# DLRM tower with pair features: each tile's embedding split into three bf16 parts in two pieces, with compares and outer products in other half-steps

## The chip, the cores and the metric

The kernel runs on one core of one Trainium2 chip. The metric is the device time of one execution in microseconds (us). The kernel before takes 898.69 us (median of 3 runs, 897.97 to 899.65).

## The reference, cut to what matters

2048 samples each look up 39 embedding rows of 16 floats. Two layers of a compressed interaction network follow, then a small MLP:

```python
e = jnp.stack([tbl_0[ids[:, 0]], ..., tbl_38[ids[:, 38]]], axis=1)      # (2048, 39, 16)
x0 = h = e
for W in (W0, W1):                       # 128 x 39*39, then 128 x 39*128
    Wr = W[:, :, 0].reshape(128, 39, Hk)
    h = jnp.einsum('bfd,bqd,hfq->bhd', x0, h, Wr)
    outs.append(h)
z = jnp.sum(jnp.concatenate(outs, axis=1), axis=2)                      # (2048, 256)
h = jnp.concatenate([z, dense_ctx], axis=1)                             # (2048, 272)
h = relu(h @ W_top1 + b_top1); h = relu(h @ W_top2 + b_top2); y = h @ W_top3
```

## The kernel before, in words

The batch is cut into 16 tiles of 128 samples. Each engine (TensorE, VectorE, ScalarE, GpSimd, SyncE) has its own instruction list, written out in order; semaphores tie the lists together. TensorE, VectorE and ScalarE all walk the same double loop: `for n in range(NT + 1)` and in it `for h in range(2 * STEPS)`, 28 half-steps. The main work of half-step h of tile n is one selection matmul on TensorE (`select`, L817 or L809, into one of three `ring` banks of PSUM), one square on ScalarE (`square`, L412, ring to Z), and every second half-step a rounding of two squares on VectorE (`high`, L616) with the remainder of the two before (`low`, L624). TensorE multiplies them with the first layer's weights four half-steps later (`layer1`, L836 to L838, three matmuls of 512 columns; L828 and L834 for the short rest rows). `layer1` waits for `low`, `high` waits for the squares, and a square waits for its selection.

All else is side work, hung on fixed half-steps by tables at the head of the file. What the change touches:

- **The gather.** GpSimd gathers the rows of 26 or 31 large tables of tile t, one indirect DMA each (L397), into `X[:, t % 2]`. It waits for `part_l`, so it starts on tile t when tile t-2 has been split.
- **The split.** Tile n+1's features X (128 x 496 floats; 416 for tiles 1 and 2) are cut during tile n into three bf16 parts, stored in X3. Four instructions do it in turn: `first_part` (ScalarE, L428), `first_rest` (VectorE, L631), `second_part` (ScalarE, L434), `last_part` (VectorE, L636). The first two hang on half-step 20, the last two on 22 (`SPLIT_AT`); for tile 1 on 22 and 23 (`FIRST_SPLIT_AT`). Tile 0 is split ahead of the loop, in two parts of 320 and 96 elements.
- **The compares.** Eight small tables are looked up on the chip by a one-hot product. `build` (VectorE, L652, `BUILD_AT`) makes it with eight compares for each half of the tables, `one_hot` (TensorE, L852) multiplies at half-steps 8 and 21, and `copy_small` (ScalarE, L447) copies the result to X3. For tiles below 3, five more tables go the same way (`copy_extra` L440, `build_extra` L666). `convert` (VectorE, L646) at half-step 22 turns the next ids into int16.
- **The transposes.** `turn_x` (TensorE, L844) at half-steps 24 and 26 transposes X3 for the next tile's selections. The first waits for `part_l`, the last of the split. `drain_xt` (ScalarE, L452) copies it out.
- **The outer products of the second layer.** For tile n-1, 16 groups of 8 samples, `outer` (TensorE, three matmuls of 320 columns, L883 to L885), each drained by `drain_g` (ScalarE, L472). `G_AT` gives their half-steps. They read XB, which SyncE fills in four quarters of eight DMAs each (`spread`, L350). Quarter 2 waits until outer 3 is done and serves outers 8 to 11; quarter 3 waits for outer 7 and serves outers 12 to 15.

On ScalarE the order inside a half-step is: square, copies of the one-hot, split, drain of H, `drain_xt`, `drain_g`. On VectorE: low, high, remainders of H and x1, split, compares, `convert`. On TensorE: select, layer1, one-hot, `turn_x`, outer.

Of the kernel before, what the change touches and what calls it, by code (L numbers as in the profile page):

```python
# [17 lines left out]
NT = B // P  # L18
# [35 lines left out]
FIRST_PARTS = ((0, 20), (20, NCORE))  # L54
# [8 lines left out]
X1_B_AT, X1_A_AT = 2, 14  # L63
OH_AT = (8, 21)
XT_AT = (24, 26)
SPLIT_AT = (20, 22)
FIRST_SPLIT_AT = (22, 23)
HT_AT = (4, 6, 7, 9)
G_AT = (10, 11, 12, 13, 14, 15, 16, 17, 18, 19, 20, 21, 22, 23, 25, 27)
L2_AT = (7, 7, 7, 6, 6, 6)  # L70
BUILD_AT = ((0, 1, 2, 3, 4, 4, 5, 5), (11, 12, 13, 16, 17, 18, 18, 19))
CONVERT_AT = 22
LEAD_CONVERT_AT, LEAD_BUILD_AT = 14, (6, 6, 7, 8, 8, 9, 10, 10)
H_AT = (5, 8, 12, 15)
# [32 lines left out]
def dlrm(nc, ids, sids, xids, tables, tsm, tsx, iota, sel, ident, w0a, w0b, comb, w1t, wt1, b1, wt2, b2, wt3, denset, y):  # L107
    ctx = ExitStack()
    with ctx:
# [174 lines left out]
            return own - 16 * FIRST_PARTS[0][1] if t % 2 == 0 else own  # L284

        def parts(t):
            return FIRST_PARTS if t == 0 else ((0, picked(t)),)

        def part_no(t, k):

            return k if t == 0 else t + 1

        def split_at(n):
            return FIRST_SPLIT_AT if n == 0 else SPLIT_AT

# [93 lines left out]
        @block.gpsimd  # L391
        def _(pool):
            pool.wait_ge(idx_ready, 16)
            for t in range(NT):
                at_least(pool, part_l, t if t >= 2 else 0)
                for f in range(picked(t)):
                    nc.gpsimd.indirect_dma_start(  # L397
                        out=X[:, t % 2, f * D:(f + 1) * D], out_offset=None, in_=tables[f],
                        in_offset=bass.IndirectOffsetOnAxis(ap=idx[:, t, f:f + 1], axis=0),
                    ).then_inc(gathered_first if t == 0 and f < FIRST_PARTS[0][1] else gathered[t % 2], 16)  # L400

        @block.scalar
        def _(act):
# [14 lines left out]
                A(H[:, :, DG * c:DG * c + DG], acc[c % 2][:, :].rearrange("p (b d) -> p b d", d=DG),  # L418
                  ACT.Copy).then_inc(h_drained, 1)

            def first_part(t, k=0):
                f0, f1 = parts(t)[k]
                if k < len(parts(t)) - 1:
                    act.wait_ge(gathered_first, 16 * f1)
                else:
                    act.wait_ge(gathered[t % 2], gathered_by(t))
                at_least(act, xt_filled, 2 * t)
                A(X3[:, :, 0, f0:f1], X[:, t % 2, f0 * D:f1 * D].rearrange("p (f d) -> p d f", d=D),  # L428
                  ACT.Copy).then_inc(part_h, 1)

            def second_part(t, k=0):
                f0, f1 = parts(t)[k]
                act.wait_ge(part_r, part_no(t, k) + 1)
                A(X3[:, :, 1, f0:f1], X[:, t % 2, f0 * D:f1 * D].rearrange("p (f d) -> p d f", d=D),  # L434
                  ACT.Copy).then_inc(part_m, 1)
# [119 lines left out]
            for n in range(NT + 1):  # L555
                t = n - 1
                for h in range(2 * STEPS):
                    if n < NT and h % 14 != 1:
                        square(STEPS * n + h // 2, h % 2)
                    if 1 <= n <= NT and h == X1_B_AT:  # L560
                        high_x1(t, 1)
                    if n < NT and h == X1_A_AT:
                        high_x1(n, 0)
                    if n + 1 < NT and h in OH_AT:
                        copy_small(n + 1, OH_AT.index(h))
                        if n + 1 < LEAD and h == OH_AT[1]:
                            copy_extra(n + 1)
                    if n + 1 < NT and h == split_at(n)[0]:
                        first_part(n + 1)
                    if n + 1 < NT and h == split_at(n)[1]:  # L570
                        second_part(n + 1)
                    if n == 0 and h == PREPARE_AT:
                        prepare_mlp()
                    for c in range(CH):
                        if n < NT and h == 2 * H_AT[c] + 1:
                            drain_h(n, c)
                        if 1 <= n <= NT and h == 2 * H_AT[c] + 1 - 2 * STEPS:
                            drain_h(t, c)
                    if 2 <= n and h == 1:
                        out1(t - 1)  # L580
                    if 2 <= n and h == len(L2_AT) - 1:
                        out2(t - 1)
                    if 1 <= n <= NT and h in ht_at(n):
                        high_ht(t, ht_at(n).index(h))
                    if n + 1 < NT and h in XT_AT:
                        drain_xt(n + 1, XT_AT.index(h))
                    if n == NT - 1 and h in MLP_INPUT_AT:
                        k = MLP_INPUT_AT.index(h)
                        if k < 2:
                            high_w(k)  # L590
                        elif k == 2:
                            mlp_input(0)
                        else:
                            dense_input(0)
                    for g in range(NG):
                        if 1 <= n and h == g_at(n)[g]:
                            drain_g(t, g)
                    if n == NT and h == L2_LAST_AT[-1]:
                        out1(t)
                        out2(t)  # L600
                    if n == NT and mlp_at(h):
                        mlp(*mlp_at(h))
# [4 lines left out]
        def _(dve):  # L607
# [16 lines left out]
                    TT(ZL[:, slots(g), :], Z[:, zslots(g), :], ZH[:, slots(g), :].bitcast(F32),  # L624
                       ALU.subtract).then_inc(zl_done, 1)

            def first_rest(t, k=0):
                f0, f1 = parts(t)[k]
                dve.wait_ge(part_h, part_no(t, k) + 1)
                x = X[:, t % 2, f0 * D:f1 * D].rearrange("p (f d) -> p d f", d=D)  # L630
                TT(x, x, X3[:, :, 0, f0:f1], ALU.subtract).then_inc(part_r, 1)  # L631

            def last_part(t, k=0):
                f0, f1 = parts(t)[k]
                dve.wait_ge(part_m, part_no(t, k) + 1)
                TT(X3[:, :, 2, f0:f1], X[:, t % 2, f0 * D:f1 * D].rearrange("p (f d) -> p d f", d=D),  # L636
                   X3[:, :, 1, f0:f1], ALU.subtract).then_inc(part_l, 1)
# [113 lines left out]
            for n in range(NT + 1):  # L751
                t = n - 1
                for h in range(2 * STEPS):
                    g = STEPS * n + h // 2
                    if h % 2 == 0 and 1 <= g <= STEPS * NT:
                        low(g - 1)
                    if h % 2 == 0 and n < NT:
                        high(g)
                    if 1 <= n <= NT and h == X1_B_AT:
                        low_x1(t, 1)  # L760
                    if n < NT and h == X1_A_AT:
                        low_x1(n, 0)
                    if 1 <= n <= NT and h in ht_at(n):
                        low_ht(t, ht_at(n).index(h))
                    if n + 1 < NT and h == split_at(n)[0]:
                        first_rest(n + 1)
                    if n + 1 < NT and h == split_at(n)[1]:
                        last_part(n + 1)
                    for half in range(2):
                        for j in range(KT):  # L770
                            if n + 1 < NT and h == BUILD_AT[half][j]:
                                build(n + 1, half, j)
                    for t_extra in range(2, LEAD):
                        if n == t_extra - 2 and h == LEAD_CONVERT_AT:
                            convert_extra(t_extra)
                        for j in range(KT):
                            if n == t_extra - 1 and h == LEAD_BUILD_AT[j]:
                                build_extra(t_extra, j)
                    if n + 2 < NT and h == CONVERT_AT:
                        dve.wait_ge(oh_built, 2 * KT * (n + 2))  # L780
                        convert(n + 2)
                    if n == 0 and h == PREPARE_AT:
                        prepare_mlp()
                    if n == NT - 1 and h - 1 in MLP_INPUT_AT:
                        k = MLP_INPUT_AT.index(h - 1)
                        if k < 2:
                            low_w(k)
                        elif k == 2:
                            mlp_input(0)
                        else:  # L790
                            dense_input(0)
                    if n == NT and mlp_at(h):
                        mlp(*mlp_at(h))
# [4 lines left out]
        def _(pe):  # L798
# [123 lines left out]
            def side(n, h):  # L922
# [25 lines left out]
                if n + 1 < NT and h in XT_AT:  # L948
                    if h == XT_AT[0]:
                        pe.wait_ge(oh_copied, 2 * n + 4)  # L950
                        pe.wait_ge(ohx_copied, min(n + 2, LEAD))
                        pe.wait_ge(part_l, n + 3)
                    else:
                        pe.wait_ge(xt_drained, 2 * n + 3)
                    turn_x(n + 1, XT_AT.index(h))
# [126 lines left out]
```

## Time and profile before

| | us |
|---|---|
| median of 3 runs | 898.69 |
| the profiled execution | 897.31 |
| its span, first to last instruction | 895.5 |
| TensorE matmul busy | 806.6 (90%) |
| VectorE busy | 595.1 (66%) |
| ScalarE busy | 525.6 (59%) |
| GpSimd busy | 542.8 (61%) |

The granted clock of TensorE was 0.979 over the span. Busy time is summed over instructions of an engine; an engine is idle while it waits for a semaphore. In the rows further down a bracket such as `[0.86 <-DVE X L636]` says that the engine stood idle 0.86 us before this instruction, and that an instruction of VectorE that wrote X at line 636 released it.

### The profile page before, as it was taken

What the parts mean: (1) busy time and instruction counts of PE and PEld (TensorE: products, weight loads), DVE (VectorE), ACT (ScalarE), POOL (GpSimd) and SP (SyncE); (2) the same over time, 40 slices, a digit from 0 to 9 for tenths busy, and PEclk for the clock granted to TensorE, in tenths of its full rate; (3) what the DMA queues carried; (4) which work ended last, traced back from release to release, by engine and by line L of the source; (5) the groups of instructions that cost most, each with busy time, mean ns of one, the idle gap of its engine ahead of it and who ended that gap; (6) DMA issues with size and microseconds to landing.
All of it is one profiled execution on the core that took longest, in us unless ns stands there. A gap on an engine that the chain in (4) does not pass through costs nothing.

```text
span 895.5 us, 15615 instructions
## 1 busy us (share of the span) xinstructions
PE 806.6 (90%) x5830; PEld 651.1 (73%) x5830; DVE 595.1 (66%) x917; ACT 525.6 (59%) x1031; POOL 542.8 (61%) x485
## 2 busy tenths in 40 slices
PE   0338799999999999999999999999999999999998
PEld 0315468788787878786878787887878787878785
DVE  2658796767777676767685867677777767573311
ACT  3224665666657575747575756666665757574644
POOL 6778777777777777777777767676767400000000
PEclk9759999999999999999999999999999999999999
DMA  9420112120111111111111121211111101000000
GB/s 222 141 54 14 37 21 46 16 50 13 29 34 29 36 29 37 29 38 26 40 24 44 19 47 17 49 14 36 28 29 33 28 6 47 18 16 20 20 1 0
DMA packets 37417, 32.17 MB, mean 36 GB/s; under 512 B 17131, under 2 KB 33787, under 8 KB 37214
## 3 DMA queue, kind: packets, MB, share of 16 engines
q1 hardware_dynamic: 21950, 27.20, 10.6%
q0 software_dynamic: 15392, 3.97, 5.2%
q8 instruction: 46, 0.75, 0.4%
q14 instruction: 29, 0.24, 0.1%
HBM read 20.61 MB, written 0.01 MB: 23 GB/s over the span
## 4 chain that ended last, share of the span: by engine, by line
PE 66%; DVE 12%; ACT 8%; DMA 5%; SPq 4%; issue 4%; DVEq 0%; ACTq 0%
PE side_b L889 14%; PE acc L836 7%; PE acc L838 7%; PE acc L837 7%; PE ring L817 6%; SPq L350 4%; ACT Z L412 3%; DVE ZL L624 3%; DVE OH L652 3%; PE side_c L852 2%; DMA G<-comb 2%; DMA XB<-X 2%; PE side_a L883 2%; DVE ZH L616 2%; PE side_c L844 2%
## 5 line engine op out<-in xcount | busy, mean ns | idle before, releaser
L397 POOL DMA_INDIRECT X<-tbl,idx x481 | 542.6, 1128 | 163.1 <-issue 144.8
L412 ACT ACTIVATE Z<-ring 128x512 f32<-128x512 f32 (+1 forms) x416 | 248.2, 599 | 107.8 <-PE ring L817 49.4
L616 DVE CAST ZH<-Z 128x1024 fp32r<-128x1024 f32 x192 | 134.6, 701 | 165.1 <-ACT Z L412 163.3
L624 DVE TENSOR_TENSOR ZL<-Z,ZH 128x1024 fp32r<-128x1024 f32 x192 | 233.9, 1218 | 1.3
L836 PE MATMUL acc<-ZH,W0H 128*128 128x512 f32 x384 | 221.5, 577 | 10.4 <-DVE ZL L624 10.3
L889 PEld LDWEIGHTS side_b<-G,W 128*128 128x128 f32 x1248 | 153.6, 192 | 7.3
L817 PE MATMUL ring<-XT,SEL 117*128 117x512 bf16 x384 | 155.1, 406 | 0.0
L889 PE MATMUL side_b<-G,W 128*128 128x128 f32 x1248 | 154.1, 275 | 0.0
L838 PE MATMUL acc<-ZH,W0L 128*128 128x512 f32 x384 | 152.1, 396 | 0.0
L837 PE MATMUL acc<-ZL,W0H 128*128 128x512 f32 x384 | 151.5, 395 | 0.0
L836 PEld LDWEIGHTS acc<-ZH,W0H 128*128 128x128 f32 x384 | 75.8, 198 | 23.2 <-DVE ZL L624 20.7
L838 PEld LDWEIGHTS acc<-ZH,W0L 128*128 128x128 f32 x384 | 72.5, 189 | 17.4
L837 PEld LDWEIGHTS acc<-ZL,W0H 128*128 128x128 f32 x384 | 73.7, 192 | 14.8
L652 DVE TENSOR_SCALAR OH<-idxs,IOTA 125x512 bf16<-125x512 int16 x256 | 81.4, 365 | 0.1
L472 ACT ACTIVATE G<-side_a 128x320 f32<-128x320 f32 x128 | 56.6, 442 | 39.5 <-PE side_a L885 39.1
L472 ACT ACTIVATE G<-side_b 128x320 f32<-128x320 f32 x128 | 56.2, 439 | 11.4 <-PE side_b L885 10.1
L817 PEld LDWEIGHTS ring<-XT,SEL 117*128 117x128 bf16 x384 | 37.8, 99 | 27.4 <-issue 5.4
L883 PE MATMUL side_a<-XB,HTH 128*128 128x320 f32 x128 | 42.6, 333 | 8.5 <-DMA XB<-X 7.4
L452 ACT ACTIVATE XT<-side_c 117x1024 bf16<-117x1024 bf16 x31 | 31.8, 1025 | 26.3 <-PE side_c L844 26.3
L844 PE MATMUL side_c<-IDB,X 128*117 128x128 bf16 x248 | 19.9, 225 | 26.8 <-DVE X L636 26.8
L883 PE MATMUL side_b<-XB,HTH 128*128 128x320 f32 x128 | 43.9, 343 | 0.0
L844 PEld LDWEIGHTS side_c<-IDB,X 128*117 128x117 bf16 x248 | 18.0, 137 | 35.3 <-issue 33.2
(127 smaller groups left out, 1068.4 us busy)
## 6 DMA issues: line engine op xcount, KB each, us to landing
XB<-X SPq DMA_DIRECT2D x512, 20.0 KB
idxb<-sids SPq DMA_DIRECT2D x16, 512.0 KB, 3.9
X<-tbl,idx POOLq DMA_INDIRECT x481, 6.7
W<-w1t SPq DMA_DIRECT2D x1, 2496.0 KB, 13.8
idxb_extra<-xids SPq DMA_DIRECT2D x1, 960.0 KB, 18.9
G<-sel SPq DMA_DIRECT2D x1, 526.5 KB
G<-w0a SPq DMA_DIRECT2D x1, 512.0 KB, 11.9
G<-w0b SPq DMA_DIRECT2D x1, 512.0 KB, 14.0
```

Source lines behind the costliest of these rows:

```text
L397: nc.gpsimd.indirect_dma_start(out=X[:, t % 2, f * D:(f + 1) * D], out_offset=None, in_=tables[f], in_offset=bass.IndirectOffsetOnAxis(ap= ...
L412: A(Z[0:rows, zslots(g).start + k, :], ring[u % BANKS][0:rows, :], ACT.Square).then_inc(z_done, 1)
L472: A(G[:, :, NB * g:NB * g + NB], g_bank(g)[:, 0:FX * NB].rearrange("p (b f) -> p f b", b=NB), ACT.Copy).then_inc(g_drained, 1)
L616: nc.vector.tensor_copy(ZH[:, slots(g), :], Z[:, zslots(g), :]).then_inc(zh_done, 1)
L624: TT(ZL[:, slots(g), :], Z[:, zslots(g), :], ZH[:, slots(g), :].bitcast(F32), ALU.subtract).then_inc(zl_done, 1)
L652: nc.vector.tensor_scalar(OH[0:VR, j, :, :].rearrange("p s b -> p (s b)"), idxs[0:VR, half * OH_HALF * P:(half + 1) * OH_HALF * P], IOTA[0 ...
L817: MM(ring[u % BANKS][:, :], SEL[:, j, :], XT[:, n % 2, :, DG * c:DG * c + DG], start=True, stop=True).then_inc(sums_filled, 1)
L836: MM(out, W0H[:, j, :], ZH[:, z, :], start=False, stop=False)
L837: MM(out, W0H[:, j, :], ZL[:, z, :], start=False, stop=False)
L838: last = MM(out, W0L[:, j, :], ZH[:, z, :], start=False, stop=(r % 3 == 0 and k == 1))
L883: MM(out, HTH[:, g, :], XB[:, :, g % HG, 0, :], start=True, stop=False)
L889: last = MM(B_BANK[:, 0:P], W1[:, f, :], G[:, f, :], start=(f == 0), stop=(f == F - 1))
```

## The change

The split of every tile is cut in two pieces: features 0 to 15 (256 elements) and the rest (240 elements, or 160 for tiles 1 and 2). Each of the four instructions becomes two. From tile 3 on (n of 2 or more) they hang on these half-steps: `first_part` and `first_rest` on 18 and 19, `second_part` on 20 and 21, `last_part` on 21 and 22. For tiles 1 and 2: `first_part` and `first_rest` on 20 and 21, both `second_part` on 22, both `last_part` on 23. Since ScalarE runs `copy_small` ahead of the split inside a half-step, the piece on 21 comes behind the copies of the one-hot. `convert` stays on 22.

The compares of the second half of the tables move from half-steps 11, 12, 13, 16, 17, 18, 18, 19 to 10, 10, 11, 12, 13, 13, 15, 15. Outers 5 to 13 move one half-step later; half-step 15 loses its outer and half-step 24 gets one, behind `turn_x`. The semaphore counts follow.

```diff
-SPLIT_AT = (20, 22)
-FIRST_SPLIT_AT = (22, 23)
+SPLIT_FROM, LATE_SPLIT_FROM = 18, 20
 HT_AT = (4, 6, 7, 9)
-G_AT = (10, 11, 12, 13, 14, 15, 16, 17, 18, 19, 20, 21, 22, 23, 25, 27)
+G_AT = (10, 11, 12, 13, 14, 16, 17, 18, 19, 20, 21, 22, 23, 24, 25, 27)
-BUILD_AT = ((0, 1, 2, 3, 4, 4, 5, 5), (11, 12, 13, 16, 17, 18, 18, 19))
+BUILD_AT = ((0, 1, 2, 3, 4, 4, 5, 5), (10, 10, 11, 12, 13, 13, 15, 15))
...
         def parts(t):
-            return FIRST_PARTS if t == 0 else ((0, picked(t)),)
+            return FIRST_PARTS if t == 0 else ((0, 16), (16, picked(t)))
         def part_no(t, k):
-            return k if t == 0 else t + 1
+            return 2 * t + k
         def split_at(n):
-            return FIRST_SPLIT_AT if n == 0 else SPLIT_AT
+            return LATE_SPLIT_FROM if n < 2 else SPLIT_FROM
...
-                at_least(pool, part_l, t if t >= 2 else 0)
+                at_least(pool, part_l, 2 * t - 2)
...                                              # ScalarE's loop
-                    if n + 1 < NT and h == split_at(n)[0]:
-                        first_part(n + 1)
-                    if n + 1 < NT and h == split_at(n)[1]:
-                        second_part(n + 1)
+                    for k in range(2):
+                        if n + 1 < NT and h == split_at(n) + k:
+                            first_part(n + 1, k)
+                        if n + 1 < NT and h == split_at(n) + 2 + (k if n >= 2 else 0):
+                            second_part(n + 1, k)
...                                              # VectorE's loop
+                    for k in range(2):
+                        if n + 1 < NT and h == split_at(n) + k:
+                            first_rest(n + 1, k)
+                        if n + 1 < NT and h == split_at(n) + 3 + (k if n >= 2 else 0):
+                            last_part(n + 1, k)
...                                              # TensorE, ahead of turn_x
-                        pe.wait_ge(part_l, n + 3)
+                        pe.wait_ge(part_l, 2 * n + 4)
```

## Rows read from the trace of the kernel before

**Rows 1.** The page, parts 1 and 5: engines busy; the selection matmuls
```profile
PE 806.6 (90%) x5830; PEld 651.1 (73%) x5830; DVE 595.1 (66%) x917; ACT 525.6 (59%) x1031; POOL 542.8 (61%) x485
...
L817 PE MATMUL ring<-XT,SEL 117*128 117x512 bf16 x384 | 155.1, 406 | 0.0
```

**Rows 2.** The waits: who waited for whom, us in total, times, longest
```profile
PE side_c L844 <- DVE X L636: 26.8, 16, 12.9
...
POOL X L397 <- DVE X L636: 15.1, 5, 3.9
PE acc L836 <- DVE ZL L624: 10.3, 20, 2.9
...
PE side_a L883 <- DMA XB<-X: 7.4, 9, 1.3
```

**Rows 3.** Timeline (start, length, engine, line, what): first transposes at n=0, 1 and 7
```profile
95.75 0.46 PE L844 MATMUL side_c<-IDB,X 128*117 128x128 bf16 x5 [3.42 <-DVE X L636]
...
139.87 0.63 PE L844 MATMUL side_c<-IDB,X 128*117 128x128 bf16 x8 [0.54 <-DVE X L636]
...
425.22 0.63 PE L844 MATMUL side_c<-IDB,X 128*117 128x128 bf16 x8 [0.86 <-DVE X L636]
```

**Rows 4.** Timeline of ScalarE and VectorE, half-steps 21 to 23 of n=7
```profile
420.13 0.42 ACT L447 ACTIVATE X<-side_c 128x192 bf16<-128x192 f32 x1 [0.32 <-PE side_c L852]
...
421.53 1.11 ACT L434 ACTIVATE X<-X 128x496 bf16<-128x496 f32 x1
422.54 0.42 ACT L472 ACTIVATE G<-side_a 128x320 f32<-128x320 f32 x1
422.86 0.58 ACT L412 ACTIVATE Z<-ring 128x512 f32<-128x512 f32 x1
...
423.48 0.70 DVE L616 CAST ZH<-Z 128x1024 fp32r<-128x1024 f32 x1 [0.86 <-ACT Z L412]
424.09 0.98 DVE L636 TENSOR_TENSOR X<-X 128x496 bf16<-128x496 f32 x1
```

**Rows 5.** Timeline of ScalarE and VectorE: tile 0's second piece, 96 elements
```profile
55.60 0.36 ACT L434 ACTIVATE X<-X 128x96 bf16<-128x96 f32 x1 [0.73 <-DVE X L631]
...
56.00 0.32 DVE L636 TENSOR_TENSOR X<-X 128x96 bf16<-128x96 f32 x1 [0.43 <-ACT X L434]
```

**Rows 6.** The chain of waits, 400 to 480 us: start, length, what
```profile
407.98 0.51 SPq L350
...
412.32 3.11 DMA XB<-X
...
462.00 0.51 SPq L350
...
466.34 3.35 DMA XB<-X
```

**Rows 7.** Timeline of ScalarE and VectorE, the split's end at n=1
```profile
136.46 0.93 ACT L434 ACTIVATE X<-X 128x416 bf16<-128x416 f32 x1
...
138.85 0.87 DVE L636 TENSOR_TENSOR X<-X 128x416 bf16<-128x416 f32 x1
139.63 0.68 DVE L646 CAST idxs<-idxb 128x1024 int16<-128x1024 int32 x1
```

**Rows 8.** Timeline: one outer (n=7), then half-steps 13 to 16 of n=8
```profile
413.14 0.31 PE L883 MATMUL side_b<-XB,HTH 128*128 128x320 f32 x1
...
413.59 0.41 PE L817 MATMUL ring<-XT,SEL 117*128 117x512 bf16 x1
...
456.30 0.61 DVE L652 TENSOR_SCALAR OH<-idxs,IOTA 125x512 bf16<-125x512 int16 x2
456.82 1.22 DVE L624 TENSOR_TENSOR ZL<-Z,ZH 128x1024 fp32r<-128x1024 f32 x1
459.02 0.60 PE L836 MATMUL acc<-ZH,W0H 128*128 128x512 f32 x1
```

More of the change, by code:

```diff
@@ L419, in drain_h, with first_part @@
                   ACT.Copy).then_inc(h_drained, 1)
-            def first_part(t, k=0):
+            def first_part(t, k):
                 f0, f1 = parts(t)[k]
-                if k < len(parts(t)) - 1:
+                if t == 0 and k == 0:
                     act.wait_ge(gathered_first, 16 * f1)
@@ L429, in first_part, with second_part @@
                   ACT.Copy).then_inc(part_h, 1)
-            def second_part(t, k=0):
+            def second_part(t, k):
                 f0, f1 = parts(t)[k]
@@ L625, in low, with first_rest @@
                        ALU.subtract).then_inc(zl_done, 1)
-            def first_rest(t, k=0):
+            def first_rest(t, k):
                 f0, f1 = parts(t)[k]
@@ L631, in first_rest, with last_part @@
                 TT(x, x, X3[:, :, 0, f0:f1], ALU.subtract).then_inc(part_r, 1)
-            def last_part(t, k=0):
+            def last_part(t, k):
                 f0, f1 = parts(t)[k]
@@ L764, in _ @@
                         low_ht(t, ht_at(n).index(h))
[L765 to L768, printed above, removed]
+                    for k in range(2):
[3 more added lines that the diff above has]
+                            last_part(n + 1, k)
                     for half in range(2):
```

## The prediction

> **What bounds the kernel now.** I read the engines' busy shares first. TensorE is busy 806.6 of 895.5 us [rows 1], so the time can fall only by stalls of TensorE that go away. The table of waits says which there are: three kinds matter inside the tile loop [rows 2]. The transpose `turn_x` waits for the last instruction of the split, 26.8 us in 16 waits; `layer1` waits for the remainders ZL, 10.3 us in 20; the outer products wait for the DMAs into XB, 7.4 us in 9. The first of these is what most of the edits touch, so I took it apart tile by tile. The longest of its waits, 12.9 us, is tile 0, ahead of the loop. Tile 1 has 3.42 and tile 2 has 0.54 [rows 3]. What is left, 26.8 - 12.9 - 3.4 - 0.5 = 10.0 us, belongs to the 13 tiles 3 to 15, 0.77 us each; a typical one is 0.86 [rows 3].
>
> Then the timeline ahead of that typical wait [rows 4]. TensorE was ready for the transpose at 425.22 - 0.86 = 424.36. The chain that made it late runs through both other engines in program order: the copy of the one-hot at 420.13, some squares and drains, the second part at 421.53, which keeps ScalarE until 422.54, one more drain, the square of half-step 23 at 422.86, VectorE's rounding at 423.48, which waited 0.86 for that square, and the last part, 424.09 to 425.07. Two instructions of the split itself stand in it, 1.11 and 0.98 us long. So the stall is not a lack of engine time: it is the position and the length of the split.
>
> **The split from tile 3 on, the main term.** A piece has 240 or 256 elements, where the trace has 496 and 96. The second part takes 1.11 us at 496 [rows 4] and 0.36 at 96 [rows 5], a slope of 0.75/400 = 1.88 ns an element: 0.63 us for the 240 of the second piece, with 0.18 us that does not shrink. The last part takes 0.98 and 0.32 us, 1.65 ns an element: 0.56 us, with 0.16 fixed. After the change the chain from the one-hot's copy holds the second piece only: the first pieces hang on half-steps 18 to 20, ahead of the one-hot's copy, and there are as many squares and drains in it as before (the drains are those of outers 10 and 11 instead of 11 and 12). So ScalarE reaches the square 1.11 - 0.63 = 0.48 us earlier, and the last part ends another 0.98 - 0.56 = 0.42 us earlier: 0.90 in sum, against waits of 0.77 in the mean. The waits of up to about a microsecond keep a remnant; I take 0.07 us a tile. Term: -10.0 + 13 x 0.07 = **-9.1 us**. The bounds: nothing gained, if the square is then late for another reason (its selection comes from TensorE itself), and all 10.0.
>
> Who pays for the other pieces? Four more instructions a tile, each with its fixed 0.16 to 0.18 us, 0.7 us in a tile, on engines that are busy 59% and 66% of the span [rows 1]. The first parts on ScalarE at 18 and 19 stand in front of the squares of 19 and 20; TensorE has three ring banks, so it feels a square only two half-steps later. `first_rest` on VectorE takes the place of three compares that stood at half-steps 18 and 19. ScalarE waits in `second_part` for `first_rest`; between the square of 19 and that wait it has a first part, a drain and a square, about 0.6 + 0.4 + 0.6 us less overlap, and VectorE needs a rounding and a first rest, 0.70 + 0.6 us. I cost both at nothing.
>
> The Trainium skill ("VectorE: DVE Perf Modes", the section on the TRN2 errata) speaks against this change: operations of these two engines that read SBUF pay a fixed latency for every instruction, and one should tile to 512 elements or more to spread it. Its terms are 224 cycles on ScalarE at 1.2 GHz, 0.19 us, and 151 cycles for such a VectorE operation at 0.96 GHz, 0.16 us. The trace agrees with both sizes [rows 4, 5]. By the rule's advice the split costs 2 x 0.19 + 2 x 0.16 = 0.70 us a tile, as an estimate from the page, and if that stood on the path it would eat the gain; this is rival D below.
>
> **Tiles 1 and 2, where the change costs.** For these, `second_part` of both pieces and the first part of the small piece stand behind the one-hot's copies, and `last_part` moved to half-step 23, behind `convert`. At n=1 the stretch held one second part of 0.93 us [rows 7]. It will hold a first part of 160 elements (0.18 + 0.30 = 0.48), a second part of 256 (0.66) and one of 160 (0.48): 1.62 - 0.93 = +0.7 us. On VectorE, `convert` of 0.68 us now runs first, and two last parts (0.58 + 0.42) replace one of 0.87: +0.8 us [rows 7]. So tile 2's wait grows from 0.54 to about 2 us: **+1.5 us**. Half-step 10 of n=1 also gets two compares beside two of the extra tables: I add **+0.6 us** for two compares of 0.3 us [rows 8], bounds 0 and 0.6. At n=0 the wait of 3.42 us came from all four instructions standing in one row behind half-step 22; now first part and rest are ahead of it, while `convert` already stood before the last part. ScalarE is some 0.6 us later at its square, VectorE's part of the chain is shorter by the rest and the wait for the second part, some 1.1 us: **-0.5 us**, bounds 0 and -1.5.
>
> **Outers one half-step later.** SyncE issues the eight DMAs of quarter 2 when outer 3 is done (half-step 13 in both kernels) and they land 412.32 + 3.11 - 407.98 = 7.45 us later [rows 6]. Outer 8 moves from 18 to 19. Between them TensorE gets one more selection and nothing else, because the same outers lie between and `layer1` of half-step 19 is empty. The selection's record is 0.41 us long [rows 1], but it overlaps its neighbours; I take 0.2 to 0.25 us. Quarter 3 lands 466.34 + 3.35 - 462.00 = 7.7 us after outer 7 [rows 6]. Outers 7 and 12 both move by one, so the waits there gain as little: the half-step that leaves is one of the short ones. Nine waits at about 0.17 us: **-1.5 us** of the 7.4 [rows 2], bounds 0 and -3.7 (9 x 0.41). The outer that moved behind `turn_x` delays nothing: from half-step 15 to 24 TensorE runs one outer, 413.59 - 413.14 = 0.45 us [rows 8], ahead of before, and gives that back at 24.
>
> **Compares.** Two more in the step of half-steps 10 and 11, one more in that of 12 and 13, two more at 15; five fewer at 16 to 19. The tightest place is `layer1` at half-step 16. There the remainder ended at 456.82 + 1.22 = 458.04 and TensorE used it at 459.02, 0.98 us of slack [rows 8]. One more compare takes 0.3 and the outer gone from half-step 15 takes 0.45. That leaves 0.2 us: no stall, by little. At n=0, where VectorE is behind, moving compares forward may gain or lose some tenths; I take 0.
>
> **The sum.** -9.1 + 1.5 + 0.6 - 0.5 - 1.5 = -9.0 us. Against the profiled execution, 897.31 us (span 895.5 and 1.8 around it), that is 888.3. The median of the runs shown is 1.4 us above that execution, so the median after should be 898.69 - 9.0 = **889.7 us**.
>
> **Rivals.**
> A, half the gain. The square of half-step 23 is held by something else, such as its selection or a drain that now comes with it, so that only VectorE's shorter last part counts: 0.42 of 0.77 us a tile. 13 x 0.42 = 5.5, with tiles 1 and 2 paid in full (+1.6) and nothing at XB: -3.9, so 894.8. For it: the square and the drains of outers stand close behind each other in rows 4. Against it: ScalarE was busy without a gap from 421.53 on, so length counts.
> B, more than forecast. The waits for XB fall by the full record of a selection and n=0 gives 1.5 back: -12.2 or so, 886.5. The 9 waits are short (0.8 us in the mean), for which it speaks.
> C, slower. VectorE's compares, packed into half-steps 10 to 15, make the remainders late. Place: `layer1` at 14, 16 and 18. Price: up to five compares of 0.3 us early, 1.5 us, against slacks of about 1 us less the 0.45 of the outer. The kernel is slower once TensorE loses over 9.0/15 = 0.6 us in each of 15 tiles; with 0.9 us a tile the time is 889.7 + 13.5 = 903. For it: the slack is 0.2 us, and `layer1` already waits 10.3 us in 20 places [rows 2]. Against it: rounding waits for squares there, which takes up what a compare adds.
> D, no change. The fixed part of four more instructions, 0.7 us a tile, lands on the path and cancels 13 x 0.7 = 9.1 us: 898.8. It would need ScalarE or VectorE to be the bound at half-steps 18 to 21, where both had gaps.
> E, the earlier split waits for the gather. Half-step 18 is some 3 us before 20. GpSimd waited 15.1 us in 5 waits for the split itself [rows 2], which is to say that it is ahead at the end; in the first tiles it is closest. Price 3 us in one or two tiles: -4, 894.
>
> **How the numbers follow.** Forecast 0.60, A and E together 0.20, B 0.09, C 0.06, D 0.05. The forecast's own range is 887 to 892. To hold 8 in 10 the range takes in most of A and of B: 885.5 to 895.5. A measurement of this kernel tells some 0.2%, 1.8 us, from no change. Faster by more: forecast, B and nearly all of A and E, 0.88; within: D and the poor end of A, 0.06; slower: 0.06.
>
> **What would show it.** In the table of waits, `turn_x` on L636 falls from 26.8 to about 18 us, of which tiles 0, 1 and 2 are over 16; its steady waits vanish, and tile 2's grows to about 2 us. The pieces of 240 to 256 elements last 0.63 to 0.66 us on ScalarE and 0.56 to 0.58 on VectorE. Waits for XB stand at about 6 us. The waits of L836 on ZL stay near 10 us; if they grow by several us, C is at work. The prediction is wrong if the steady waits of `turn_x` remain above 0.3 us, or if the idle time shows up in `layer1` or in the outers.

## The result, and the profile after

The changed kernel takes 884.84 us (median of 4 runs, 883.07 to 885.22), beside 899.17 for the kernel before on the same chip (4 runs, 897.97 to 901.35): a ratio of 0.983, 95% interval 0.981 to 0.986. The forecast was 889.7 with a range of 885.5 to 895.5, so the direction was right and the gain was larger than the range allowed, 14.3 us by the medians where 9.0 were forecast. The profiled execution took 883.07 us, span 881.3 (897.31 and 895.5 before), so 14.2 us lie in the spans, and I divide those.

The page after, parts 1 and 5. The columns are busy us (share) and instructions, then busy and mean ns, then idle time before the group and what ended it.

```profile
PE 804.4 (91%) x5830; PEld 650.7 (74%) x5830; DVE 597.1 (68%) x947; ACT 525.7 (60%) x1061; POOL 560.3 (64%) x485
...
L818 PE MATMUL ring<-XT,SEL 117*128 117x512 bf16 x384 | 155.6, 407 | 0.0
```

Against [rows 1] VectorE does 2.0 us more in 30 more instructions, ScalarE 0.1 us more in 30 more. TensorE runs the same 5830 matmuls; it is busy 2.2 us less and idle 12.0 us less. So most of what went is idle time, and the table of waits says which (us in total, times, longest):

```profile
POOL X L396 <- issue: 146.3, 480, 0.3
...
PE side_c L845 <- DVE X L636: 16.1, 3, 13.0
...
PE acc L837 <- DVE ZL L624: 9.8, 21, 2.9
...
PE side_a L884 <- DMA XB<-X: 5.8, 10, 0.9
```

`turn_x` waits 16.1 us in 3 places where it waited 26.8 in 16 [rows 2]. The three are tile 0 ahead of the loop (13.0), and n=0 and n=1; from n=2 on there is none. The remainders stand as before (9.8 beside 10.3 us) and the waits for XB fell from 7.4 to 5.8. GpSimd, which waited 15.1 us for the split, has no such wait left.

The timeline of ScalarE, VectorE and TensorE in half-steps 21 to 24 of n=6 is the counterpart of [rows 4]; ahead of it stand the transposes at n=0 and n=1, the counterparts of [rows 3]:

```profile
96.30 0.63 PE L845 MATMUL side_c<-IDB,X 128*117 128x128 bf16 x8 [1.56 <-DVE X L636]
...
139.45 0.63 PE L845 MATMUL side_c<-IDB,X 128*117 128x128 bf16 x8 [1.47 <-DVE X L636]
...
367.72 0.43 ACT L446 ACTIVATE X<-side_c 128x192 bf16<-128x192 f32 x1
...
367.97 0.65 ACT L433 ACTIVATE X<-X 128x240 bf16<-128x240 f32 x1
...
368.80 0.63 ACT L411 ACTIVATE Z<-ring 128x512 f32<-128x512 f32 x1
...
369.85 0.59 ACT L411 ACTIVATE Z<-ring 128x512 f32<-128x512 f32 x1
370.48 0.69 DVE L616 CAST ZH<-Z 128x1024 fp32r<-128x1024 f32 x1 [0.25 <-ACT Z L411]
...
371.09 0.57 DVE L636 TENSOR_TENSOR X<-X 128x240 bf16<-128x240 f32 x1
...
372.04 0.61 PE L845 MATMUL side_c<-IDB,X 128*117 128x128 bf16 x8
```

From the copy of the one-hot to the end of the last part it now takes 371.09 + 0.57 - 367.72 = 3.94 us; in [rows 4] it was 424.09 + 0.98 - 420.13 = 4.94. The pieces last 0.65 and 0.57 us where 0.63 and 0.56 were forecast. TensorE comes to the transpose at 372.04 without a bracket: it waits no more.

**Where the 14.2 us are.** I use marks that both traces have: the start of the first one-hot copy, and of the copies `drain_xt` behind `turn_x` (two for each tile).

| stretch | before | after | difference |
|---|---|---|---|
| to the first one-hot copy | 33.47 | 34.80 | +1.3 |
| to the first `drain_xt` of n=0 | 62.95 | 62.17 | -0.8 |
| to its second | 4.12 | 2.54 | -1.6 |
| to the first `drain_xt` of n=1 | 39.99 | 40.60 | +0.6 |
| 13 tiles, to that of n=14 | 616.63 | 603.33 | -13.3 |
| to the end of the span | 138.3 | 137.9 | -0.5 |

The first line is start-up, ahead of everything that changed; over fourteen traces, these two and the twelve of the runs below, it lies anywhere from 32.7 to 35.4. The last but one line is 47.43 us for each tile before and 46.41 after, and this period is the sharpest measure that the traces give: two more traces of the changed kernel have 46.33 and 46.32.

### The profile page after: what moved, and what is told of

The parts are those of the page before. It is cut to its first block, busy times and chain, and to the rows that moved or that the text cites. A ratio compares the mean times of both kernels' runs of the same rounds, so it can differ in the third digit from the quotient of the medians.

```text
span 881.3 us, 15690 instructions
## 1 busy us (share of the span) xinstructions
PE 804.4 (91%) x5830; PEld 650.7 (74%) x5830; DVE 597.1 (68%) x947; ACT 525.7 (60%) x1061; POOL 560.3 (64%) x485
## 4 chain that ended last, share of the span: by engine, by line
PE 71%; DVE 10%; SPq 7%; DMA 6%; ACT 4%; issue 3%; ACTq 0%; DVEq 0%
PE side_b L890 14%; PE acc L837 8%; PE acc L838 8%; PE acc L839 8%; PE ring L818 7%; SPq L349 6%; DMA XB<-X 3%; DVE ZL L624 3%; DMA G<-comb 3%; DVE OH L652 2%; PE side_a L884 2%; PE side_c L853 2%; PE side_b L884 2%; PE side_c L845 2%; PE side_b L886 2%
## 5 line engine op out<-in xcount | busy, mean ns | idle before, releaser
L396 POOL DMA_INDIRECT X<-tbl,idx x481 | 560.1, 1164 | 149.3 <-issue 146.3
L837 PEld LDWEIGHTS acc<-ZH,W0H 128*128 128x128 f32 x384 | 75.6, 197 | 22.8 <-DVE ZL L624 20.6
L652 DVE TENSOR_SCALAR OH<-idxs,IOTA 125x512 bf16<-125x512 int16 x256 | 79.2, 360 | 0.1
L471 ACT ACTIVATE G<-side_a 128x320 f32<-128x320 f32 x128 | 56.8, 444 | 35.4 <-PE side_a L886 35.4
L471 ACT ACTIVATE G<-side_b 128x320 f32<-128x320 f32 x128 | 56.0, 437 | 14.2 <-PE side_b L886 13.2
L884 PE MATMUL side_b<-XB,HTH 128*128 128x320 f32 x128 | 40.9, 320 | 0.0
L699 DVE TENSOR_TENSOR ZL<-Z,ZH 128x512 fp32r<-128x512 f32 x16 | 11.1, 692 | 43.4 <-ACT ZH L509 43.4
L885 PE MATMUL side_b<-XB,HTH 128*128 128x320 f32 x128 | 39.7, 310 | 0.0
```

Of the source, the lines that this page charges most:

```text
L396: nc.gpsimd.indirect_dma_start(out=X[:, t % 2, f * D:(f + 1) * D], out_offset=None, in_=tables[f], in_offset=bass.IndirectOffsetOnAxis(ap= ...
L471: A(G[:, :, NB * g:NB * g + NB], g_bank(g)[:, 0:FX * NB].rearrange("p (b f) -> p f b", b=NB), ACT.Copy).then_inc(g_drained, 1)
L652: nc.vector.tensor_scalar(OH[0:VR, j, :, :].rearrange("p s b -> p (s b)"), idxs[0:VR, half * OH_HALF * P:(half + 1) * OH_HALF * P], IOTA[0 ...
L837: MM(out, W0H[:, j, :], ZH[:, z, :], start=False, stop=False)
L884: MM(out, HTH[:, g, :], XB[:, :, g % HG, 0, :], start=True, stop=False)
```

## The experiments

The theories: (1) the steady stall goes because the split's pieces are short and early, whatever the rest does; rival: the other two edits are not side effects but needed for it. (2) The later outers give more than was forecast because they wait less for XB; rival: for another reason. (3) What the first tiles still wait for is the order of the program, and can be moved. Each kernel is built from the changed one or from the kernel before, as its diff says.

### The changed kernel again, twice

> The changed kernel once more, so that its parts are compared with it on one chip. Both theories: 14 us below the kernel before, 885, ratio 0.984.

> The changed kernel again, on the chip of the three that follow, as their base: 14 to 17 us below before, 883.

882.40 us beside 898.33 (ratio 0.983, 0.980 to 0.985) and 881.05 beside 898.62 (0.981, 0.979 to 0.983). So the gain is 14.3, 15.9 and 17.6 us beside three sets of runs of the kernel before, and the period scatters by 0.1 us.

### Each edit alone, and two without the third

Diffs against the changed kernel for the first and last:

```diff
 # split_only: the split cut and moved, outers and compares as before
-G_AT = (10, 11, 12, 13, 14, 16, 17, 18, 19, 20, 21, 22, 23, 24, 25, 27)
-BUILD_AT = ((0, 1, 2, 3, 4, 4, 5, 5), (10, 10, 11, 12, 13, 13, 15, 15))
+G_AT = (10, 11, 12, 13, 14, 15, 16, 17, 18, 19, 20, 21, 22, 23, 25, 27)
+BUILD_AT = ((0, 1, 2, 3, 4, 4, 5, 5), (11, 12, 13, 16, 17, 18, 18, 19))
 # old_outers: split and compares changed, outers as before: the G_AT edit alone
```

`outers_only` is the kernel before with the new `G_AT` alone, `compares_only` the kernel before with the new `BUILD_AT` alone.

> The kernel before with the split in two pieces at the new half-steps, outer products and compares where they were. Theory 1 (the three edits act each for itself, and the split is worth what turn_x waited, 10 us): 10 us below before, 889; the steady waits of turn_x on L636 vanish, half-steps 8 to 21 last as long as before (18.1 us where XB is not late). Theory 2 (the moved compares make the room that the split needs: three compares and two first rests would stand together on VectorE at half-steps 18 and 19, 0.9 + 1.1 us): layer1 then waits for ZL at half-step 22, some 0.5 us a tile, and the gain is 4 us or less, 895.

> The kernel before with outers 5 to 13 one half-step later and nothing else. Theory 1 (it takes 0.3 us a tile off by removing the pause of TensorE between the short rest matmul of half-step 18 and outer 8, and shortens the waits for XB; the waits of turn_x stay, 0.8 us a tile): 3 to 4 us below before, 895.5. Rival, from the prediction (only nine waits for XB get shorter by half a selection): 1.5 us below, 897.5.

> The kernel before with the compares of the second half moved to half-steps 10 to 15 and nothing else. Theory 1 (they are hidden on VectorE in both places from tile 3 on, and take 0.5 to 1.5 us off in tile 1, where VectorE is behind): 0 to 1.5 us below before, 898.5. Rival C of the prediction (they make the remainders late): above before, 900 or more.

> The changed kernel with the outer products where they were before: split and compares changed. Theory A (split and compares belong together: the split alone only moved 10 us of waits from turn_x to the one-hot product, which waited for the compares; with both moved the waits are gone, and the outers add their own 4 to 5 us): 10 us below before, 888.5, no waits of the one-hot product on L652. Theory B (all three are needed together): 894 or more, with a wait that neither the changed kernel nor the one with the split alone shows.

| kernel | us | before beside it | ratio (95%) | us a tile | `turn_x` waits, those 13 tiles | XB waits, those 13 tiles |
|---|---|---|---|---|---|---|
| before | 899.17 | | | 47.43 | 10.0 | 6.8 |
| split_only | 896.24 | 898.33 | 0.997 (0.996 to 0.998) | 47.35 | 0 | 3.9 |
| outers_only | 893.92 | 898.33 | 0.995 (0.993 to 0.997) | 47.19 | 7.8 | 4.1 |
| compares_only | 899.09 | 898.33 | 1.001 (0.999 to 1.003) | 47.48 | 8.2 | 8.9 |
| old_outers (split, compares) | 889.63 | 899.01 | 0.990 (0.988 to 0.993) | 46.66 | 0 | 6.8 |
| after (all three) | 884.84 | 899.17 | 0.983 (0.981 to 0.986) | 46.41 | 0 | 5.7 |

The last three columns are for the 13 tiles between the marks at n=1 and n=14. Alone the edits give -2.1, -4.4 and +0.8 us, -5.7 in sum; together 14 or more. Theory 1 falls. In `split_only` the steady waits of `turn_x` are gone and yet a tile is only 0.08 us shorter. The table of waits of `split_only` has a line that neither the kernel before nor the changed one has:

```profile
PE side_c L853 <- DVE OH L652: 10.7, 12, 1.0
```

and its timeline of VectorE and TensorE at n=8 shows where it comes from:

```profile
464.45 0.59 DVE L631 TENSOR_TENSOR X<-X 128x256 f32<-128x256 f32 x1
464.96 0.75 DVE L652 TENSOR_SCALAR OH<-idxs,IOTA 125x512 bf16<-125x512 int16 x2
465.63 0.61 DVE L631 TENSOR_TENSOR X<-X 128x240 f32<-128x240 f32 x1
466.10 0.34 DVE L652 TENSOR_SCALAR OH<-idxs,IOTA 125x512 bf16<-125x512 int16 x1
...
466.59 0.96 PE L853 MATMUL side_c<-TP,OH 125*128 125x48 bf16 x32 [0.98 <-DVE OH L652]
```

The two first rests, 1.2 us together, were put at half-steps 18 and 19 ahead of the last three compares, and the one-hot product of half-step 21 waits for the last compare. The 10.0 us that left `turn_x` came back as 10.7 us one product earlier. (The second theory for `split_only` had the crowding right and the place wrong: it put the wait at `layer1` of half-step 22.) With the compares out of the way (`old_outers`) the wait is gone, and the period falls by 47.43 - 46.66 = 0.77 us, just what `turn_x` had waited in the mean (10.0/13). `compares_only`, slower by nothing that can be told, shows that this edit earns nothing by itself: it is what lets the split's gain through.

The later outers give 46.66 - 46.41 = 0.25 us a tile on top, 0.33 and 0.34 by the other two traces, and 0.24 alone: 3.1 to 4.4 us, where 1.5 was forecast. The steady waits for XB account for 1.1 to 2.1 of it (6.8 to 5.7, 4.6 and 4.7). Part of the rest is a pause that the table of waits puts down to no engine and no DMA. A timeline of TensorE in the kernel before, half-step 18 of n=13, where outer 8 follows the short rest matmul:

```profile
698.75 0.41 PE L817 MATMUL ring<-XT,SEL 117*128 117x512 bf16 x1
698.79 0.60 PE L828 MATMUL acc<-ZF,W0H 88*128 88x512 f32 x1
699.44 0.39 PE L883 MATMUL side_a<-XB,HTH 128*128 128x320 f32 x1
```

and the same half-step after (n=6), where outer 7 stands there:

```profile
362.60 0.60 PE L829 MATMUL acc<-ZF,W0H 88*128 88x512 f32 x1
363.04 0.32 PE L884 MATMUL side_b<-XB,HTH 128*128 128x320 f32 x1
...
363.77 0.38 PE L884 MATMUL side_a<-XB,HTH 128*128 128x320 f32 x1
```

The outer starts 0.65 us behind the short matmul here, and 0.65 to 0.78 in ten of the 14 tiles before; in the other four it is 1.1 and more, with a wait for XB. After, it is 0.44 in all 14. Outer 8 now stands behind a selection, and its first record is 0.38 us as before. Only half of the difference comes through: in the tiles with the shortest periods, where hardly a wait is recorded, the period falls from 46.11 to 46.17 us (`old_outers`, four tiles) to 45.97 to 46.11 (after, five tiles), some 0.1 us, or 1.3 in 13 tiles. What the pause consists of the trace doesn't say, and that its shortening is what the period gained is argued from these sizes, not shown by a run of its own.

### Position or length? The split early but uncut

```diff
 # whole_early: compares and outers as in the changed kernel, the split in one piece
+EARLY_SPLIT_AT = (18, 20, 21)      # n of 2 and more: first two parts, second_part, last_part
+            return FIRST_PARTS if t == 0 else ((0, picked(t)),)
```

> The changed kernel with each tile's features in one piece again: from tile 3 on first part and rest on half-step 18, second part on 20, last part on 21; tiles 1 and 2 as in the kernel before. Theory position (what counts is that the split stands ahead of the one-hot's copy, not that it is cut): as fast as the changed kernel within 2 us, 882 to 885. Theory length (instructions of 1.1 us in front of the squares of half-steps 18 to 20 make selections, or the one-hot's compares and the remainders, late): 5 us or more above the changed kernel, 888.

889.52 us beside 899.01 (0.989, 0.987 to 0.992), 46.81 us a tile: neither side in full. Against the changed kernel (46.32 to 46.41) the cut is worth 0.4 to 0.5 us a tile, although `turn_x` waits in no steady tile here either. Against the kernel before, position, compares and outers together give 0.6. The outers give 0.24 to 0.34 of that by the runs above, so the position with the compares is worth 0.3 to 0.4, if the edits add. An uncut split on other half-steps than 18, 20 and 21 was not run. The timeline of ScalarE and VectorE in `whole_early`, n=6:

```profile
369.91 1.03 DVE L633 TENSOR_TENSOR X<-X 128x496 f32<-128x496 f32 x1
...
370.98 1.10 ACT L436 ACTIVATE X<-X 128x496 bf16<-128x496 f32 x1 [0.90 <-DVE X L633]
...
372.28 0.60 ACT L414 ACTIVATE Z<-ring 128x512 f32<-128x512 f32 x1
```

ScalarE stands still 0.90 us for the whole rest, then is busy 1.10 us with the whole second part, and the square behind it starts only at 372.28. With two pieces one engine can do a piece while the other does the other. Behind it the remainders come later, and `layer1` waits for them, more in its weight loads (PEld, which overlap the matmul before) than in its matmuls. The tables of waits of `whole_early`, then of the changed kernel:

```profile
PEld acc L838 <- DVE ZL L626: 29.1, 44, 3.2
PE acc L838 <- DVE ZL L626: 12.7, 29, 2.9
...
PEld acc L837 <- DVE ZL L624: 20.6, 25, 3.2
```

For the matmuls it is 12.7 us in 29 places against 9.8 in 21, for the weight loads 29.1 in 44 against 20.6 in 25: the stall moved there in part. In the 13 tiles TensorE is idle 1.6 us more than in the changed kernel and busy 3.5 us more with the same matmuls, so much of it hides in records that count as busy.

### XB given more time

```diff
 # outers_gap18: the free half-step is 18 instead of 15, so outers 5 to 7 keep their places
-G_AT = (10, 11, 12, 13, 14, 16, 17, 18, 19, 20, 21, 22, 23, 24, 25, 27)
+G_AT = (10, 11, 12, 13, 14, 15, 16, 17, 19, 20, 21, 22, 23, 24, 25, 27)
```

> The changed kernel with outers 5, 6 and 7 back on half-steps 15, 16 and 17, so that the half-step without an outer is 18 and not 15. Quarter 3 of XB is then asked for one short half-step earlier while outer 12 stays on 23. Theory XB (what is left of the steady waits is DMA time between outer 7 and outer 12): waits for XB fall from 5.8 us to under 2, 2 to 3 us below the changed kernel, 880. Rival (SyncE still issues quarter 2 when outer 7 is done, so nothing comes earlier; and 15 without an outer gave VectorE and ScalarE room): no difference or 1 us above.

The waits for XB fall as the one theory says, but the time does not: 886.10 us beside 899.01 (0.987, 0.984 to 0.989), 46.49 us a tile against 46.32 to 46.41. Its table of waits:

```profile
PE side_c L845 <- DVE X L636: 17.3, 6, 12.8
PE acc L837 <- DVE ZL L624: 11.6, 29, 2.9
...
PE side_a L884 <- DMA XB<-X: 2.5, 5, 0.9
```

3.3 us less for XB, 1.2 more for `turn_x`, 1.8 more for `layer1`. In the 13 tiles it is 3.1 less for XB and 0.7 and 1.4 more for the other two: TensorE, earlier at half-step 19, meets the other two engines instead of the DMA, and the XB waits were the nearest limit with the next one close behind. That is 1.0 to 2.2 us of the time. The rest of what this kernel is slower by lies in the first tiles of its trace. Its stretch to the transposes of n=0 is 64.62 us, where the changed kernel has 62.1 to 62.4; the granted clock there is 0.72 over 80 to 84 us and 0.50 over 84 to 88. Its stretch at n=1 is 1.3 to 1.4 us longer, with a wait of `turn_x` of 2.2.

### Early tiles

```diff
 # convert_23: the ids' conversion behind the last parts
-CONVERT_AT = 22
+CONVERT_AT = 23
 # early_tile2: besides, n=1 gets the steady tiles' half-steps for the split
-            return LATE_SPLIT_FROM if n < 2 else SPLIT_FROM
+            return LATE_SPLIT_FROM if n < 1 else SPLIT_FROM
 # prepare_26: VectorE's and ScalarE's preparation of the MLP later in tile 0
-PREPARE_AT = 12
+PREPARE_AT = 26
 # early_prepare: all three
```

> The changed kernel with convert on half-step 23, which on VectorE only changes its place at n=0 and n=1: behind the last parts instead of ahead of them. If its 0.68 us stands on the path there, 0.6 us less in each of two tiles: 1.2 us below the changed kernel, 881.2, and the waits of turn_x at n=0 and 1 fall from 1.5 to 0.9 us. If something else is next there, no difference.

> The changed kernel with convert on half-step 23 and tile 2 split at the half-steps of the later tiles (18 to 22), so that only tile 1 keeps the late ones. Theory (tile 2's wait at turn_x is only the program order behind the one-hot's copies; its gather lands before half-step 18): the wait at n=1, 1.5 us in the changed kernel and 0.8 with convert on 23, goes to 0; 2 us below the changed kernel, 881 or less. Rival E of the prediction (the gather of tile 2 has not landed at half-step 18): ScalarE waits for a DMA there and the time does not fall, or rises by up to 3 us.

> The changed kernel with the MLP weights' rounding (prepare_mlp, 1.2 + 0.7 us of VectorE, 1.7 of ScalarE) moved from half-step 12 to 26 of n=0. It tests what the prediction did not see in the first tile: a stall of layer1 of about 3.4 us behind VectorE, after which the granted clock drops for some 4 us. Theory: the stall shrinks by about 2 us and the drop of the clock goes with it, another 1 to 2 us: 3 us below the changed kernel. Rival: VectorE is as full at half-step 26 and the stall only moves: no difference within 1 us.

> Both of the last two edits together. If they act in different tiles, their gains add up: 5 us below the changed kernel, 878. If prepare_mlp at half-step 26 delays the start of tile 1, less than the earlier split alone.

| kernel | us | ratio (95%) | first one-hot copy to first `drain_xt` of n=0 | to its second | to the first of n=1 | `turn_x` waits, n=0, n=1 |
|---|---|---|---|---|---|---|
| before | 899.17 | | 62.95 | 4.12 | 39.99 | 3.42, 0.54 |
| old_outers | 889.63 | 0.990 | 63.21 | 2.55 | 41.41 | 1.58, 1.80 |
| after, three traces | 884.84, 882.40, 881.05 | 0.983, 0.983, 0.981 | 62.17, 62.43, 62.09 | 2.54, 2.56, 2.59 | 40.60, 40.67, 40.58 | 1.56 or 1.57; 1.47, 1.62, 1.23 |
| convert_23 | 880.67 | 0.980 (0.978 to 0.982) | 61.93 | 2.66 | 39.98 | 0.94, 0.81 |
| early_tile2 | 880.51 | 0.980 (0.978 to 0.982) | 64.74 | 2.66 | 39.18 | 0.97, none |
| prepare_26 | 883.69 | 0.984 (0.981 to 0.986) | 60.63 | 3.82 | 42.42 | 1.50, 1.15 |
| early_prepare | 880.76 | 0.980 (0.978 to 0.982) | 60.57 | 3.82 | 41.29 | 0.96, none |

Moving `convert` takes 0.6 us out of the wait at n=0, 0.4 to 0.8 out of that at n=1, and 0.6 out of the stretch at n=1. The earlier split at n=1 takes away the rest of that wait, the stretch falls by another 0.8, and nothing waits for the gather. By their medians both are the fastest versions here, but the interval of `early_tile2` overlaps that of the changed kernel on the same chip (0.979 to 0.983), so one microsecond or less is seen in the stretches, not in the time. Moving the preparation of the MLP takes 1.5 us out of the first stretch and pays 1.3 and 1.8 in the next two (the changed kernel against `prepare_26`): moved, not removed, though the granted clock was 1.00 over 80 to 88 us there. All three edits together (`early_prepare`) do not add up: 880.76 us where 878 was expected.

The 64.74 us of `early_tile2` up to n=0 are no work of its edits, one of which stands alone in `convert_23` (61.93) and the other acts at n=1. They go with the clock. Among the twelve traces that keep `prepare_mlp` in its place, the granted clock over 84 to 88 us is 0.50 in four (`compares_only`, `whole_early`, `outers_gap18`, `early_tile2`), and this stretch is 64.6 to 65.1 us; in the other eight the clock is 0.60 to 1.00 and the stretch 61.9 to 63.2. That is some 2 us, more than any edit of this section moves in one stretch. No run here sets the clock by itself, so this reading rests on how the twelve traces fall into two groups.

## Why the prediction was right and wrong

The main term held. Two steps failed on the side of too little gain: the term for the outers was mis-sized (1.5 us, 3.1 to 4.4 measured), and a change of the granted clock behind a shorter stall at n=0, 1.6 us, stood in no term. A third, the cost of tile 2 and its compares (2.1 us, 0.6 measured), was too dear.

**The steady split (forecast -9.1).** Measured -10.0 us: 0.77 us a tile, `old_outers` against before. The chain of [rows 4] was read rightly, the durations of the pieces came out within 0.02 us, and the remnant of 0.07 us a tile that I left does not exist. "Four instructions a tile" landed beside other work: rivals A and D fell. The Trainium skill's rule that the prediction weighed ("VectorE: DVE Perf Modes", the section on the TRN2 errata) has the size of the fixed part right: with 0.18 and 0.16 us of it the durations of the pieces came out as forecast. Its advice to keep instructions long would have chosen `whole_early`, which is 0.4 to 0.5 us a tile slower than two pieces. Nor did the fixed part add up in full to busy time: 30 more instructions on each engine would make 4.8 us on VectorE and 5.4 on ScalarE, and the pages show 2.0 and 0.1 more (4.1 and 1.6 in `split_only`). Records of neighbours overlap, as above: the copy at 367.72 lasts until 368.15, and the piece behind it starts at 367.97.

**"`first_rest` on VectorE takes the place of three compares".** That sentence costed the exchange at nothing and was right on the sum, but it hid a condition. I treated the compares' move as an edit with a possible price and no worth. `split_only` shows that without it 10.7 us come back at the one-hot product. The forecast was for all edits together, so this cost it nothing; a forecast for the split alone would have been wrong by nearly the whole gain.

**The outers (forecast -1.5): mis-sized.** 3.1 to 4.4 us measured. The term "nine waits at about 0.17 us" (its own text had taken 0.2 to 0.25 for the step, which makes 1.8 to 2.3) is met by the waits it was about, 1.1 to 2.1 us. What it left out is time that carries no releaser's name, the 0.65 or more instead of 0.44 us ahead of outer 8 in every tile, of which some 1.3 us came through; for about 1 us of the gain no place was found. The matmuls' waits for another engine were read as the whole of what TensorE can gain, and they aren't.

**Tile 2 (forecast +1.5): mis-sized.** The wait at n=1 grew from 0.54 to 1.47 us, +0.9, where a wait of about 2 was forecast; with the old outers it was 1.65 (`split_only`) and 1.80 (`old_outers`), nearer to it. The stretch at n=1 grew by 1.1 to 1.4 us with the old outers (`split_only` 41.13, `old_outers` 41.41, against 39.99), and the later outers took 0.7 to 0.8 of it back, which I had not counted for this tile.

**Two compares at n=1 (forecast +0.6): did not happen.** `compares_only` has 40.16 us there against 39.99 before, and `outers_only` 40.23 without them: 0.2 us at most.

**n=0 (forecast -0.5, bounds 0 and -1.5): about right in its own stretch, and the larger effect was missed.** The stretch to the transposes is 0.8 us shorter (0.5 and 0.9 by the other traces). But the next one, between the two transposes, is 1.6 us shorter, and that is TensorE's clock. Two answers of the view by stretches, the kernel before (busy us of the engines, then the granted clock as the third number from the end):

```profile
92.00:96.00 4.00, 0.58 (x7) 0.28 (x6) 3.31 (x5) 1.66 (x3) 3.08 (x4) 1.00 0.25 65
96.00:100.00 4.00, 4.00 (x20) 2.79 (x19) 2.71 (x3) 2.49 (x4) 3.09 (x4) 0.60 0.33 99
```

and after:

```profile
84.00:88.00 4.00, 4.00 (x11) 1.68 (x9) 3.54 (x6) 2.75 (x6) 3.09 (x4) 0.60 0.18 31
96.00:100.00 4.00, 3.70 (x28) 2.99 (x29) 2.74 (x4) 2.98 (x5) 3.08 (x4) 1.00 0.47 139
```

Before, TensorE stood idle 3.42 us ahead of the transposes at n=0 [rows 3], and the clock granted in the 4 us behind them is 0.60, mostly the lower level, 1.2 GHz; the records show 20 matmuls there, and 28 in the changed kernel. Of the four traced kernels with the old early split, with stalls of 3.15 to 3.42 us, three show this (before, `compares_only`, `whole_early`: 4.09 to 4.13 us between the two copies) and one does not (`outers_only`, 2.54 us behind a stall of 3.25). Of the eight traced kernels with the new split at n=0 that keep `prepare_mlp` in its place, with stalls of at most 1.58 us, none does (2.54 to 2.66). So the shorter stall is worth 1.6 us beyond its own length where the drop comes, which it did in three of the four traces with the long one. The changed kernel has such a drop of its own at 84 to 88 us, behind a wait of `layer1` of 2.9 us; `after_again`, the same kernel, waits 2.5 us there and has 1.00. Length alone does not decide: the kernel before waits 2.9 us there too, and has 1.00.

**The sum.** In the 13 steady tiles 13.3 instead of 10.6: 0.9 from the remnant, 1.8 from the outers. Up to n=1, -1.75 (-0.8, -1.6 and +0.6) instead of +1.6: 1.6 from the clock, 1.5 from n=1 (0.6 where 2.1 was forecast), 0.3 from n=0. Start-up took 1.3 back, and the end gave 0.5. That is 9.0 + 2.7 + 3.4 - 1.3 + 0.5 = 14.3, to rounding the 14.2 of the spans.

Rival B (more than forecast, -12.2, with 0.09) named the places XB and n=0 and had the better number, partly by luck: it had the XB waits fall by 3.7 us, and they fell by 1.1 to 2.1; n=0 gave its 1.5 only by way of the clock, which B did not have. C, the compares making the remainders late, fell: 9.8 us in 21 places against 10.3 in 20. E fell: no transpose and no part waits for the gather (its -4 us would also have made 894.7 and not 894).

## What to carry to other kernels

When several edits come together, ask of each inserted instruction what stands behind it in its engine's order: the gain of the split alone came back at once as a wait for the compare that it had been put in front of, and only the runs of single edits and of two together show that the plain-looking edit is the one that lets the gain through. Side work that goes to and fro between two engines can be worth cutting in two even at a fixed 0.16 to 0.18 us for each instruction (0.4 to 0.5 us a tile here), since one engine can work on a piece while the other has the other. And do not take the matmuls' lines in a table of waits for all that an edit can give: the weight loads have lines of their own, and the period of a tile between two marks holds the pauses that carry no name.

## What the runs showed of the hardware

TensorE's granted clock behind nearly the same stall was not the same in every trace. Over 4 us behind a stall of 3.15 to 3.42 us at n=0 it was 0.60 to 0.65 in three traces (before, `compares_only`, `whole_early`) and 1.00 in the fourth (`outers_only`, stall 3.25); behind stalls of 0.9 to 1.6 us at the same place it was 1.00 in all ten others. Around the wait of `layer1` of 2.85 to 2.88 us earlier in n=0 it fell in seven of ten traces, to 0.50 to 0.75 over 84 to 88 us, and stayed at 1.00 in three; with 2.5 us (`after_again`, `old_outers`) it stayed at 1.00. A drop cost 1.6 us in the one place and, where it lasted longest, some 2 us in the other.

Start-up up to the first one-hot copy varied by 2.7 us between traces, which is more than several of the effects studied here: the period of a tile repeats within 0.1 us, while the intervals of the ratios reach 1.2 to 2.5 us to either side.
